# A new slot table for the attention stage of a one-layer language model

### What is the reference?

```python
h = jnp.take(W, x, axis=0)                                   # (2, 1024, 256)
xn = layernorm(h)
q, k, v = split(xn @ wqkv)                                   # 16 heads of 64
q, k = rope(q) / sqrt(64), rope(k)
probs = softmax(q @ k.T + causal)
h = h + (probs @ v) @ wo
xn = layernorm(h)
top_w, top_idx = top_k(softmax(xn @ router.T), 2)
h = h + sum_k top_w[k] * down[e_k] @ (silu(gate[e_k] @ xn) * (up[e_k] @ xn))
```

### Which lines change?

The slot tables are new. A projection's two halves (`f` 0 and 1) run in one slot instead of two, and so do the two halves of the value projection. The maximum pieces, the outputs and the projections are placed so that after a query and key projection only one other use of the pairs falls in the next two slots. The vector engine's `context_low` and `residual` get tables of their own, one slot after the tensor engine's context transpose and output. `negate` and `max_rows` move from slots -9 and -8 to -7 and -6. Within a slot, TensorE now does the context transposes and the maximum-row transpose first. In SyncE's queue, the stack of the first half is loaded ahead of the store of the second half's high part.

```diff
-QK_AT = (-45, -39)
-ROPE_AT = (-43, -37)
-SUM_AT = (-41, -35)
-HIGH_AT = (-39, -33)
-LOW_AT = (-37, -31)
-MAX_AT = {-26: 0, -25: 1, -24: 2, -23: 3, -21: 4, -20: 5, -19: 6, -16: 7, -15: 8, -14: 9, -11: 10, -10: 11}
-NEGATE_AT, ROWS_AT = -9, -8
-V_AT, VHIGH_AT, VLOW_AT = -5, -3, -2
+QK_AT = (-44, -37)
+ROPE_AT = (-43, -36)
+SUM_AT = (-41, -34)
+HIGH_AT = (-39, -32)
+LOW_AT = (-37, -30)
+MAX_AT = {-28: 0, -25: 1, -24: 2, -23: 3, -21: 4, -19: 5, -16: 6, -15: 7, -14: 8, -12: 9, -9: 10, -8: 11}
+NEGATE_AT, ROWS_AT = -7, -6
+V_AT, VHIGH_AT, VLOW_AT = -5, -4, -3
 VALUES_AT = {6: (0, (0, 1, 2, 3)), 12: (0, (4,)), 13: (0, (5,)), 15: (0, (6,)), 16: (0, (7,)),
              21: (1, (0, 1, 2, 3)), 23: (1, (4,)), 24: (1, (5,)), 25: (1, (6,)), 26: (1, (7,))}
 NORMAL_AT = {7: (0, 0), 17: (0, 1), 22: (1, 0), 27: (1, 1)}
-CONTEXT_AT = {24: 0, 28: 1}
-OUTPUT_AT = {26: 0, 30: 1}
-FIRST_SLOT, END_SLOT = QK_AT[0], SLOTS * (NU - 1) + max(OUTPUT_AT) + 1
-
-X_AT = {SLOTS * i + 15: 2 + i for i in range(2)}
+CONTEXT_AT, CONTEXT_LOW_AT = {24: 0, 29: 1}, {25: 0, 30: 1}
+OUTPUT_AT, ADD_AT = {26: 0, 31: 1}, {27: 0, 32: 1}
+FIRST_SLOT, END_SLOT = QK_AT[0], SLOTS * (NU - 1) + max(ADD_AT) + 1
+
+X_AT = {SLOTS * i + 16: 2 + i for i in range(2)}
...
 # SyncE, per unit
                     store_rows(n + 2, 0, 1)
+                    load_stacks(n + 2, 0)
                     store_rows(n + 2, 1, 0)
                 if 0 <= n + 1 < NU:
                     max_row(n + 1)
                 if n + 2 < NU:
                     store_rows(n + 2, 1, 1)
-                    load_stacks(n + 2, 0)
                     load_stacks(n + 2, 1)
...
 # TensorE: project(n, c, f) becomes project(n, c) with a loop over f,
 # project_values(n, c) becomes project_values(n) with a loop over all 8 token tiles
...
             for g in range(FIRST_SLOT, END_SLOT):
                 if g == 0:
                     pe.wait_ge(s_setup, 4)
+                for n, half in events(g, CONTEXT_AT):
+                    context(n, half)
+                if unit_at(g, ROWS_AT) is not None:
+                    max_rows(unit_at(g, ROWS_AT))
                 if 0 <= g < SLOTS * NU:
                     scores(g // SLOTS, g % SLOTS)
                 for n, i in events(g, MAX_AT):
                     max_piece(n, i)
-                for c in range(2):
-                    for f in range(2):
-                        if unit_at(g - f, QK_AT[c]) is not None:
-                            project(unit_at(g - f, QK_AT[c]), c, f)
-                for n, half in events(g, CONTEXT_AT):
-                    context(n, half)
+                for n, c in events(g, {QK_AT[0]: 0, QK_AT[1]: 1}):
+                    project(n, c)
                 for n, j in events(g, OUTPUT_AT):
                     output(n, j)
                 if g - 3 in X_AT:
                     x_transpose(X_AT[g - 3])
-                for c in range(2):
-                    if unit_at(g - c, V_AT) is not None:
-                        project_values(unit_at(g - c, V_AT), c)
+                if unit_at(g, V_AT) is not None:
+                    project_values(unit_at(g, V_AT))
                 for n, what in events(g, VALUES_AT):
                     values(n, *what)
-                if unit_at(g, ROWS_AT) is not None:
-                    max_rows(unit_at(g, ROWS_AT))
...
 # VectorE, per slot, after the rotary products
+                for n, j in events(g, ADD_AT):
+                    residual(n, j)
                 for n, i in events(g, MAX_AT):
                     maximum(n, i)
-                for n, half in events(g, CONTEXT_AT):
+                for n, half in events(g, CONTEXT_LOW_AT):
                     context_low(n, half)
-                for n, j in events(g, OUTPUT_AT):
-                    residual(n, j)
```

More of the change, by code:

```diff
@@ L497, in x_transpose, with project @@
                 mm.then_inc(s_xtp, 1)
-            def project(n, c, f):
+            def project(n, c):
                 b, u = divmod(n, NP_)
                 tok = S * b + 512 * c
[L502 to L521, removed]
+                ps = pair_turn(("qk", n, c))
+                pe.wait_ge(w_low_ready, u + 1)
+                pe.wait_ge(s_xT, 2 * b + c + 1)
+                for f in range(2):
                     for kc in range(KC):
@@ L523, in project_values @@
                         for a, d in ((0, 0), (0, 1), (1, 0)):
-                            mm = nc.tensor.matmul(ps[:, c, i * P:(i + 1) * P], xT[:, a, kc, tok:tok + P],
+                            mm = nc.tensor.matmul(ps[:, f, :], w16[:, d, kc, u, P * f:P * (f + 1)],
+                                                  xT[:, a, kc, tok:tok + 512],
+                                                  start=(kc == 0 and a == 0 and d == 0), stop=(kc == KC - 1 and a == 1))
+                mm.then_inc(qk_ready, 1)
@@ L525, in project_values @@
+            def project_values(n):
+                b, u = divmod(n, NP_)
+                ps = pair_turn(("v", n, 0))
+                for i in range(BT):
+                    tok = S * b + P * i
+                    for kc in range(KC):
+                        for a, d in ((0, 0), (0, 1), (1, 0)):
+                            mm = nc.tensor.matmul(ps[:, i // 4, (i % 4) * P:(i % 4 + 1) * P], xT[:, a, kc, tok:tok + P],
                                                   w16[:, d, kc, u, 2 * P:3 * P],
@@ L526, in project_values @@
                                                   start=(kc == 0 and a == 0 and d == 0), stop=(kc == KC - 1 and a == 1))
-                if c == 1:
-                    mm.then_inc(v_ready, 1)
+                mm.then_inc(v_ready, 1)
             def max_piece(n, i):
```

### Where does the old version spend its time?

The page is one execution under the profiler, slowest core; times in us unless marked ns, Lnnn a source line. Parts: engine busy times, 40 slices in busy tenths (PEclk is TensorE's granted clock), DMA queues, the critical chain, the costliest instruction groups (busy, mean ns, idle before and its releaser), DMA issues. The chain is left out here.

```text
span 1198.5 us, 23916 instructions
## 1 busy us (share of the span) xinstructions
PE 879.2 (73%) x8914; PEld 627.9 (52%) x8915; DVE 661.1 (55%) x1111; ACT 540.6 (45%) x1142; POOL 577.8 (48%) x540
## 2 busy tenths in 40 slices
PE   2366878878878878878877878755005999999980
PEld 1133555555555555655655656645003777777760
DVE  4657456566656566666565666356742444444444
ACT  2125564555554554555554556648332233233220
POOL 6226474675674675675674675656681111111110
PEclk9668888989988989989898989975557999999995
DMA  4332328321321221321311311204661111111106
GB/s 149 101 88 76 75 71 212 94 66 46 81 71 28 80 61 38 81 63 36 81 54 36 90 53 37 98 25 125 234 222 45 39 44 39 39 44 39 39 27 214
DMA packets 71730, 94.24 MB, mean 79 GB/s; under 512 B 6784, under 2 KB 61312, under 8 KB 71392
## 3 DMA queue, kind: packets, MB, share of 16 engines
q1 hardware_dynamic: 65360, 79.57, 23.1%
q0 software_dynamic: 4176, 11.43, 2.7%
q10 hardware_dynamic: 2112, 2.10, 0.5%
HBM read 59.67 MB, written 33.33 MB: 78 GB/s over the span
## 5 line engine op out<-in xcount | busy, mean ns | idle before, releaser
L376 POOL TENSOR_TENSOR probs<-p,probs 128x512 f16<-128x512 f32 (+3 forms) x384 | 360.7, 956 | 275.9 <-ACT probs L426 275.2
L425 ACT ACTIVATE p<-st 128x512 f32<-128x512 f32 (+3 forms) x384 | 190.4, 496 | 269.2 <-PE st L564 149.1
L698 DVE TENSOR_REDUCE mx<-pair 128x2 f32<-128x1024 f32 (+1 forms) x192 | 182.3, 957 | 196.7 <-PE pair L542 170.2
L539 PE MATMUL pair<-stack 128*128 128x512 f16 (+3 forms) x384 | 111.7, 356 | 109.6 <-DVE rope_b L683 64.1
L426 ACT ACTIVATE probs<-st 128x512 f16<-128x512 f32 (+3 forms) x384 | 190.9, 497 | 0.0
L1138 POOL DMA_INDIRECT choice_y<-y_sb,store_index x39 | 37.4, 958 | 229.9 <-DVE y_sb L1214 229.9
L559 PE MATMUL st<-stack 128*128 128x512 f16 (+3 forms) x384 | 133.1, 348 | 19.7 <-ACT probs L426 19.7
L579 PEld LDWEIGHTS ctx<-v,probs 128*128 128x128 f16 x3456 | 131.1, 101 | 21.5 <-issue 4.8
L579 PE MATMUL ctx<-v,probs 128*128 128x65 f16 x3456 | 138.9, 198 | 3.9 <-DVE v L692 2.4
L561 PE MATMUL st<-aug 65*128 65x512 f16 (+3 forms) x384 | 134.9, 351 | 0.0
L539 PEld LDWEIGHTS pair<-stack 128*128 128x128 f16 x384 | 35.5, 103 | 145.9 <-DVE rope_b L683 75.9
(11 more groups left out here) (143 smaller groups left out, 1434.8 us busy)
## 6 DMA issues: line engine op xcount, KB each, us to landing
qk_rows<-high SPq DMA_DIRECT2D x32, 256.0 KB, 2.5
qk_rows<-low SPq DMA_DIRECT2D x32, 256.0 KB, 2.5
stack<-qk_rows SPq DMA_DIRECT2D x32, 256.0 KB, 3.7
stack<-qk_rows SPq DMA_DIRECT2D x64, 128.0 KB, 3.7
aug<-qk_rows SPq DMA_DIRECT2D x32, 256.0 KB, 4.0
w_in<-gate SPq DMA_DIRECT2D x8, 704.0 KB, 4.9
w_in<-up SPq DMA_DIRECT2D x8, 704.0 KB, 5.0
w_in<-down SPq DMA_DIRECT2D x8, 640.0 KB, 6.0
```

The lines of the kernel that those rows point to most:

```text
L376: nc.gpsimd.tensor_tensor(p16[1][:, s // NPC, c:c + w], p32[:, s % RING, 0:w], p16[0][:, s // NPC, c:c + w], ALU.subtract).then_inc(plo_do ...
L425: nc.scalar.activation(p32[:, s % RING, 0:w], st_ps[s % 2][:, 0:w], ACT.Exp)
L539: mm = nc.tensor.matmul(ps[:, hh, 0:w], stack[:, n % 3, 2 + hh, qt * P:(qt + 1) * P], stack[:, n % 3, hh, 512 * hf:512 * hf + w], start=Tr ...
L698: nc.vector.reduce_max(mx[:, hf, :].rearrange("p (h q) -> p h q", h=2)[:, :, qt], pair_ps[PAIR["max", n, i] % 2][:, :, 0:w], AX.X).then_in ...
```

### How long did it take before?

| | before |
|---|---|
| time, median of 3 runs | 1202.49 us (1200.78 to 1207.07) |
| the profiled execution's own time | 1200.49 us |
| its span | 1198.5 us |
| TensorE matmuls busy, whole span | 879.2 us (73%) |
| VectorE busy | 661.1 us (55%) |
| GpSimd busy | 577.8 us (48%) |
| ScalarE busy | 540.6 us (45%) |
| 380 to 480 us: TensorE, VectorE, ScalarE, GpSimd busy | 82.30, 59.99, 53.92, 63.86 us |
| 480 to 580 us: the same | 79.93, 62.77, 56.15, 66.18 us |
| granted TensorE clock, share of full speed, in both stretches | 0.92 |
| 850 to 1198 us (expert tiles and combination): TensorE busy | 253.90 us |

### What was expected?

TensorE paces the attention; 36 of 400 us of its waits go, 4 us per unit, 64 us in all, taken as 57 for less overlap in the first and last units: 1145 us, 1110 to 1185 in 8 of 10 cases.

### Faster or slower?

The kernel now needs 5.7% less time.

| | before | after |
|---|---|---|
| time, median | 1202.09 us (4 runs, 1200.78 to 1207.07) | 1133.95 us (4 runs, 1131.28 to 1138.07) |
| ratio, 95% interval | | 0.9429 (0.9388 to 0.947) |
| span of the profiled execution | 1198.5 us | 1133.3 us |
| TensorE matmuls busy | 879.2 us | 854.7 us |
| rest of the span | 319.3 us | 278.6 us |

The span is 65.2 us shorter. Of that, 40.7 us are TensorE's idle time and 24.5 us its busy time, though both kernels issue the same 8914 matmuls.

The account below looks back on a forecast made before the run.

Parts of the forecast that it names:

- The main step: Attention: most TensorE waits for rotary products and value halves go, 5.8 us per unit, 94 us as upper bound.
- Cause of the wait for the products: Projection pairs: reused one or two slots later, before VectorE's products end; three slots remove most of 38.6 us.
- Value halves: Value pair: next user comes four slots later instead of two, removing most of 13.9 us, 1.5 us per unit.
- this term of the sum: Value pair's wait in the attention: most of 13.9 us removed, 1.5 us per unit.
- What was left over: TensorE's waits, 180 to 580 us: 12.7 m, 20 exponentials, 5 rope, 2 values; 40 of 76 us remain.
- Busy time: TensorE's work: nothing is computed less; no gain in busy time was counted.
- The way to be slower: Attention: bursts starve ScalarE and GpSimd, longer maximum-row path delays first scores, costing over 4 us; about 1230 us; slower 0.11.
- The wait for the maximum row: Before the maximum-row transpose: the wait for m stays, 12.7 us from 180 to 580 us.

Follow-up runs that it names:

- the first spacing: Kernel before, with maximum piece 6 and the second output moved to slot 7, leaving the first projection's bank pair alone for three slots: 1163.1 us, ratio 0.9668.

### Why was the prediction right?

The forecast was 1145 us, 57 us less than before; measured were 1133.95 us, 68 us less. The main step held: TensorE's waits for a pair of banks that VectorE still had to empty went. For the rotary products they fell from 64.1 to 4.2 us, for the value halves from 23.2 to 3.5 us. That the total came out so near is in part luck. The forecast was made of idle time alone; TensorE's idle time fell by 40.7 us, not 57, and 24.5 us of busy time, which the forecast did not count, made up for it.

The main cause of the shorter time is that TensorE no longer comes back to a projection's banks up to 3.2 us before VectorE has emptied them. In the kernel before, with only the first projection's pair left alone for three slots (one maximum piece and the second output moved), the time fell from 1203.85 to 1163.1 us, 41 us, more than half of the whole gain. In the profiled execution of that kernel, idle time was 12.9 us shorter and busy time 16.8 us, at a granted clock of 0.94 instead of 0.91 in the middle of the attention. That shorter waits let the clock rise fits these numbers, but it was not shown. A second part is the single burst: with the projections split over two slots again and all else as after, the kernel took 1150.07 us, 16 us more than the 1133.95 us. All of that is idle time: TensorE waited 14.2 us more for the low half of the context and 6.5 us more for the products, and less elsewhere. The parts do not add up exactly, because each moves the others' waits.

Point by point:

- **Cause of the wait for the products.** The prediction put it down to the early next user of the pair alone, and set 5.3 us, three slots of mean length, against 2.4 us of products. It left out that the products started 1.7 us late, behind the low half of the context. With three slots of distance but the old order on VectorE, 1.40 us of the 3.24 us were left in the unit looked at; with the old distance, but the low half and the residual add a slot later, so that the products started 0.13 us after the projection, 1.68 us were left. In the kernel after, the second transposes of the context stand a slot later and the products start 0.14 us after the projection. The 5.3 us were too many as well. The slots behind a projection are shorter than the mean: in the kernel after, TensorE was ready for the next use of the first pair 2.9 us after the projection. In the kernel before, the second projection's pair already had three slots. That projection ended at 298.18 us (the first line here), TensorE was ready for the pair's next use 1.5 us later, and waited 1.05 us:

```profile
296.72 1.46 PE L509 MATMUL pair<-xT,w_in 128*128 128x512 f16 x6
...
300.73 0.61 PE L539 MATMUL pair<-stack 128*128 128x512 f16 x2 [1.05 <-DVE rope_b L683]
```

- **Two slots in the kernel after.** With two maximum pieces moved back, so that the pairs have two slots of distance, the kernel after took 1141.59 us, only 7.6 us more. The waits for the products were back at 28.6 us and idle time was 18.5 us more, but busy time was 11.5 us less. What took the busy time down is open.
- **Value halves.** The prediction gave 1.5 us per unit for them. Their wait did go, but taken alone on top of the first spacing the value projection in one slot changed the time by less than the runs spread: 1160.36 against 1163.1 us. The exponentials' wait grew by 11.4 us in its place. As far as this run shows, this term of the sum was too large.
- **What was left over.** The prediction left 40 us of waits in the 400 us looked at; 50.6 us were there. The exponentials took 10.6 us, not 20; the maximum row 19.6 us, not 12.7; and 15.9 us for the low half of the context had not been foreseen at all. That last wait comes in large part from the new slots of the low half and the residual add: with both put back into the slots of the transposes and the output, it was 6.1 us in this stretch, and the kernel took 1122.43 us, 11.5 us less than the change as made. Not all of the 11.5 us is this wait: over the whole span idle time fell by 4.2 us and busy time by 8.3 us. (Two small slips of the working: 16 units of 5.8 us are 93 us, not 94, and three slots of 1.8 us are 5.4 us, not 5.3. Neither matters.)
- **Busy time.** The prediction said that nothing is computed less, and counted no gain there. The same matmuls took 24.5 us less, while the granted clock in the middle of the attention was 0.97 instead of 0.91. This missing term is more than the 11 us by which the forecast was too high.
- **The way to be slower**, in which the bursts starve ScalarE and GpSimd and the longer way to the maximum row holds up each unit's first scores, did not outweigh the gain. ScalarE does go without work for a while (2.38 us before one exponential behind a projection), but it has time to spare: it was busy 300 of 500 us. The wait for the maximum row did not stay, as the sum had it, but grew from 22.6 to 35.5 us and is now the largest inside the attention.

The rule that the Trainium skill gives in "Perfetto Trace Analysis", section "Matmuls", that independent groups of matmuls should rotate through PSUM banks so that the emptying of one overlaps the matmuls of the next, is borne out with a restriction: both kernels rotate over the same two pairs, and 60 us of waits for the products lay in when each pair's turn came and how soon it was emptied.

Not settled: the second projection's new place, the new order within TensorE's slots and SyncE's earlier load were not run alone, so how the remaining gain divides among them is open.

### What carries over to other kernels?

When engines go through a fixed table of slots in order, set the time between a producer's last instruction and the next user of its buffer against the consumer's whole way, including what stands in front of the consumer on its own engine; here that was 1.7 us of a wait of 3.2 us. Take the distance from the slots in question and not from the mean slot: a slot is 1.8 us in the mean, but three of them gave 2.9 us behind one projection and 1.5 us behind another. A consumer moved a slot back frees its engine, but whoever waits for it pays: check the next reader before moving it. A wait that is removed may show only part of its length in the idle time, since the engine runs on to the next wait: here 79.6 us of waits for the products and the value halves went, and 40.7 us of idle time.

### What did the runs show of the hardware?

The granted clock of TensorE fell to half, the lower of its two levels (1.2 GHz), for a few microseconds after some single waits inside otherwise busy units. The kernel after, in windows of 2 us (busy time and number of TensorE's matmuls, of its weight loads, of VectorE, ScalarE and GpSimd, then the granted clock, the DMA share and GB/s):

```profile
330.00:332.00 2.00, 0.29 (x2) 0.00 (x0) 1.93 (x5) 1.93 (x3) 2.00 (x4) 1.00 0.70 187
332.00:334.00 2.00, 1.75 (x11) 1.08 (x12) 1.33 (x2) 1.05 (x3) 1.99 (x2) 0.79 0.39 131
334.00:336.00 2.00, 2.00 (x22) 2.00 (x20) 0.00 (x0) 1.23 (x4) 2.00 (x3) 0.50 0.01 1
336.00:338.00 2.00, 2.00 (x28) 1.80 (x27) 0.00 (x0) 0.00 (x0) 0.57 (x1) 0.86 0.40 132
```

TensorE was idle for 1.96 us, waiting for the maximum row; then the clock dropped, and the 48 value matmuls behind it took 4.35 us, against 2.84 us in a unit where it stayed whole. So a wait can cost more than its length. It doesn't do so each time: in another unit of the same kernel a wait of 1.97 us at the same place was followed by a whole clock. The kernel before has two waits of 3.24 us at the same place of two units. The clock was whole behind the one that ended at 289.02 us and half behind the one that ended at 332.10 us:

```profile
288.00:292.00 4.00, 2.98 (x43) 2.37 (x44) 2.78 (x3) 1.08 (x2) 0.93 (x2) 1.00 0.00 0
...
332.10 1.03 PE L539 MATMUL pair<-stack 128*128 128x512 f16 x2 [3.24 <-DVE rope_b L683]
332.00:334.00 2.00, 1.90 (x6) 0.74 (x7) 0.87 (x2) 0.00 (x0) 0.00 (x0) 0.50 0.00 0
```

And in the kernel after with two maximum pieces moved back by two slots the clock was 1.00 from 180 to 680 us, though from 180 to 580 us alone TensorE waited 20 times for the products, never for more than 1.0 us, and 10 times for the maximum row, never for more than 1.4 us. The Trainium skill, "TensorE: Matmul & The Clock Gate", section "A second HAM failure mode: psum-queue depth-cycling", tells of a kernel that idles briefly and often between groups of matmuls in its PSUM banks and so swings between the half and the whole clock. The traces here agree as far as they go: 0.91 with 64.1 us of waits for the products, 0.97 with 4.2 us. But 1.00 with 28.6 us shows that the sum of these waits does not decide it alone, and the two waits of 3.24 us show that the length and the place of a single wait do not either. What decides it is open.
